# Second weights prepared beside the first FFN block, own positions for the first four chunks, and the second bias added to the residual rows by GpSimd

**Trace summary.** The page is one execution under the profiler, slowest core; times in us unless marked ns, Lnnn a source line. Parts: engine busy times, 40 slices in busy tenths (PEclk is TensorE's granted clock), DMA queues, the critical chain, the costliest instruction groups (busy, mean ns, idle before and its releaser), DMA issues.

```text
span 1898.7 us, 31275 instructions
## 1 busy us (share of the span) xinstructions
PE 1814.9 (96%) x10917; PEld 1394.7 (73%) x10917; DVE 1395.4 (73%) x2849; ACT 1156.6 (61%) x2004; POOL 1031.5 (54%) x930
## 2 busy tenths in 40 slices
PE   5789999999999999999999999999999999999998
PEld 3677777777777777777777777777777777777776
DVE  4656777868777787877778687787878778777654
ACT  4444666657566665756666575665656566565654
POOL 2434565555556555555655555565555556555554
PEclk9768999999999999999999999999999999999999
DMA  6621121221212122131212113121121312111110
GB/s 194 186 78 51 56 73 62 73 67 45 95 47 83 56 66 80 40 100 57 73 56 78 68 40 100 45 80 61 53 93 40 100 45 67 61 45 63 45 45 23
DMA packets 99888, 132.46 MB, mean 70 GB/s; under 512 B 11426, under 2 KB 44258, under 8 KB 99732
## 3 DMA queue, kind: packets, MB, share of 16 engines
q1 hardware_dynamic: 99732, 130.47, 21.3%
HBM read 96.89 MB, written 33.55 MB: 69 GB/s over the span
## 4 chain that ended last, share of the span: by engine, by line
PE 73%; DVE 9%; issue 7%; POOL 6%; ACT 3%; DVEq 1%; DMA 1%; SPq 0%; POOLq 0%; ACTq 0%
PE zpsum L924 29%; PE ypsum L907 22%; PE bank L1072 5%; PE bank L1035 3%; PE bank L1059 3%; PE bank L1049 2%; POOL ylo L409 2%; POOL ybuf L420 2%; DVE ybuf L698 2%; PE bank L978 2%; PE zpsum L922 1%; PE bank L1009 1%; PE bank L957 1%; PE bank L963 1%; PE bank L1000 1%
## 5 line engine op out<-in xcount | busy, mean ns | idle before, releaser
L409 POOL TENSOR_TENSOR ylo<-ybuf,yhi 128x512 fp32r<-128x512 f32 x256 | 345.2, 1349 | 445.1 <-ACT yhi L502 442.8
L907 PE MATMUL ypsum<-hhi,w 128*128 128x512 f32 x1024 | 446.0, 436 | 30.6 <-DVE vhalf L687 24.0
L924 PE MATMUL zpsum<-w2h,yhi 128*128 128x512 f32 x1024 | 408.3, 399 | 2.4 <-POOL ylo L409 2.3
L907 PE MATMUL ypsum<-hlo,w 128*128 128x512 f32 x1024 | 402.7, 393 | 0.0
L924 PE MATMUL zpsum<-w2l,yhi 128*128 128x512 f32 x1024 | 400.8, 391 | 0.0
L924 PE MATMUL zpsum<-w2h,ylo 128*128 128x512 f32 x1024 | 400.5, 391 | 0.0
L488 ACT ACTIVATE ybuf<-ypsum,b1c,s1c 128x512 f32<-128x512 f32 x256 | 198.4, 775 | 310.7 <-PE ypsum L907 214.4
L420 POOL TENSOR_TENSOR ybuf<-ybuf,vhalf 128x512 f32<-128x512 f32 x256 | 329.3, 1286 | 105.6 <-DVE vhalf L687 102.7
L687 DVE SCALAR_TENSOR_TENSOR ybuf<-ypsum,s1c,ybuf 128x512 f32<-128x512 f32 x256 | 191.4, 748 | 174.4 <-PE ypsum L907 109.2
L907 PEld LDWEIGHTS ypsum<-hhi,w 128*128 128x128 f32 x1024 | 192.5, 188 | 125.9 <-DVE vhalf L687 34.6
L498 ACT ACTIVATE vhalf<-ypsum,s1c 128x512 f32<-128x512 f32 x256 | 176.0, 688 | 151.9 <-PE ypsum L907 149.9
(11 more groups left out here) (158 smaller groups left out, 2635.5 us busy)
## 6 DMA issues: line engine op xcount, KB each, us to landing
vaug<-in_ctx_dram SPq DMA_DIRECT2D x64, 256.0 KB, 3.3
xres<-in_x_dram SPq DMA_DIRECT2D x64, 256.0 KB, 2.6
resid_scratch<-xres SPq DMA_DIRECT2D x64, 256.0 KB, 2.0
rin<-resid_scratch SPq DMA_DIRECT2D x64, 256.0 KB, 4.6
out_dram<-rin SPq DMA_DIRECT2D x64, 256.0 KB, 3.2
xin<-in_x_dram SPq DMA_DIRECT2D x60, 256.0 KB, 3.0
cin<-in_ctx_dram SPq DMA_DIRECT2D x60, 256.0 KB, 2.7
early_x<-in_L_ffn_fc_q_dram SPq DMA_DIRECT2D x16, 256.0 KB, 5.4
```

What stands on the lines that cost most here:

```text
L409: pool.tensor_tensor(ylo[:, (u - 1) % YD, :], ybuf[:, (u - 1) % 2, :], yhi[:, (u - 1) % YD, :].bitcast(F32), ALU.subtract).then_inc(ylo_re ...
L907: last = pe.matmul(ypsum[k % 2][:, :], w1[:, k, j * P:(j + 1) * P], ht[:, n % 2, k, :], start=ht is hhi, stop=ht is hlo)
L924: last = pe.matmul(zpsum[m][:, :], yt, wt[:, j, :], start=False, stop=j == NJ - 1 and wt is w2h and yt.tensor is ylo[:, 0, :].tensor)
```

**Old kernel.**

- time, median of 3 runs: 1899.94 us (1898.17 to 1900.42)
- profiled execution, its time and its span: 1900.41 us, 1898.7 us
- TensorE matmuls (PE), busy: 1814.9 us, 96% of the span
- VectorE (DVE), busy: 1395.4 us, 73%
- ScalarE (ACT), busy: 1156.6 us, 61%
- GpSimd (POOL), busy: 1031.5 us, 54%
- PE busy from 400 to 1800 us: 1370.69 us of 1400 us
- granted TensorE clock, mean: 0.978 of full speed

**Computes.**

```python
# per sequence; _layernorm over the features
ifg = concatenate([q, k, v]); ig = ifg @ igate_w.T + igate_b; fg = ifg @ fgate_w.T + fgate_b
log_f = log_sigmoid(fg); cs = cumsum(log_f)
log_D = where(tril, cs[:, None] - cs[None, :], -inf) + ig[None, :]
D = exp(log_D - max(log_D)); C = (q k^T / sqrt(DH)) * D
h = (C / (maximum(|sum(C)|, exp(-max(log_D))) + EPS)) @ v
x = x + _layernorm(h) * ln_scale
# FFN; w = (w_int - 128) * scales, one scale per 128 rows and column
y = silu((_layernorm(x) * gamma + beta) @ w1 + fc1_bias)      # 512 -> 2048
out = x + 0.5 * (y @ w2 + fc2_bias)                           # 2048 -> 512
```

**Change tried.** The two-row bias matmul goes; the bias, halved, stays in SBUF as 128 equal rows (`b2h`), and GpSimd adds it to each chunk's residual row before the row is stored. The second weights are staged in `rin` instead of in a half of `early_c`, and their 16 pieces begin at position 74, one every five positions, so that most of them fall into the first FFN block; the first weights begin one slot later. Several positions of `STAGE` and `GATE` move by a few places, and the first four chunks and the first gate group get positions of their own. Waits are added where the new order needs them.

```diff
-    "T_act": (-4, 0), "exp": (0, 11), "hn": (1, 13), "r": (1, 14), "hhi": (2, 7),
+    "T_act": (-4, 0), "exp": (0, 11), "hn": (1, 13), "r": (1, 14), "hhi": (2, 6),
 
     "hlo": (2, 7), "hint": (0, 9), "weigh": (0, 14), "hout": (1, 4), "state": (1, 6), "h_stats": (1, 5),
-    "hs": (1, 5), "x1": (1, 8), "o_stats": (1, 9), "coef": (1, 12), "x_stats": (-5, 8), "q_norm": (-5, 12),
-
-    "norm": (1, 4), "h_rstd": (1, 7), "rstd": (1, 10), "kg": (1, 0), "decay": (0, 8), "mask": (0, 13),
-
-    "x_in": (-5, 0), "c_in": (-5, 4), "v_in": (0, 9), "x_res": (0, 15), "res": (1, 14),
+    "hs": (1, 7), "x1": (1, 8), "o_stats": (1, 9), "coef": (1, 12), "x_stats": (-5, 8), "q_norm": (-5, 12),
+
+    "norm": (1, 4), "b2": (1, 14), "h_rstd": (1, 6), "rstd": (1, 10), "kg": (1, 0), "decay": (0, 8), "mask": (0, 11),
+
+    "x_in": (-6, 15), "c_in": (-5, 6), "v_in": (0, 9), "x_res": (1, 2), "res": (1, 14),
 }
 
 GATE = {
-    "G1": (-1, 2), "G1_act": (-1, 2), "G2": (-1, 8), "G2_act": (-1, 9), "lf": (-1, 9), "cum": (-1, 9),
-    "gmax": (-1, 14), "nm": (-1, 13), "side_a": (-1, 14), "side_b": (0, 1), "side_c": (0, 1), "exps": (0, 3),
+    "G1": (-1, 2), "G1_act": (-1, 2), "G2": (-1, 8), "G2_act": (-1, 9), "lf": (-1, 10), "cum": (-1, 11),
+    "gmax": (-1, 14), "nm": (-1, 13), "side_a": (-1, 14), "side_b": (0, 0), "side_c": (0, 2), "exps": (0, 3),
     "fl": (0, 4), "rside": (0, 7), "ET": (0, 8), "fac": (0, 7),
 }
+
+FIRST = {
+    "h": 16, "upd": 18, "hT": 36, "inter": 10, "arg": 6, "score": 14, "exp": 9, "hn": 33, "r": 31, "hhi": 39,
+    "hlo": 39, "hint": 10, "weigh": 10, "hout": 18, "state": 21, "h_stats": 22, "hs": 22, "x1": 25, "o_stats": 25,
+    "coef": 26, "norm": 21, "h_rstd": 23, "kg": 19, "decay": 8, "mask": 9, "v_in": 5, "x_res": 16, "res": 32,
+    "b2": 29,
+}
+FIRST_GATE = {
+    "G1": -13, "G1_act": -10, "G2": -10, "G2_act": -10, "lf": -7, "cum": -4, "gmax": -2, "nm": -5, "side_a": -2,
+    "side_b": 1, "side_c": 3, "exps": 2, "fl": 1, "rside": 4, "ET": 3, "fac": 6,
+}
+FIRSTS = 4
+
+
+W1_SLOT, W2_POS, SHIFT_SLOT = 0, 74, 4
...
-        b2hl = sb("b2hl", [P, D], F32R)
-        ones2 = sb("ones2", [P, 1], F32R)
+        b2h = sb("b2h", [P, D])
...
+        def place(stage, c):
+
+            if 0 <= c < FIRSTS and stage in FIRST:
+                return FIRST[stage] + POS * c
+            off, p = STAGE[stage]
+            return POS * (c + off) + p
+
+        at_pos = {stage: {place(stage, c): c for c in range(NS)} for stage in STAGE}
+
         def due(stage, s, pos):
 
-            off, p = STAGE[stage]
-            return s - off if p == pos and is_chunk(s - off) else -1
+            return at_pos[stage].get(POS * s + pos, -1)
+
+        def gate_place(step, n):
+            if n == 0 and step in FIRST_GATE:
+                return FIRST_GATE[step]
+            off, p = GATE[step]
+            return POS * (SIDE * n + off) + p
+
+        gate_at = {step: {gate_place(step, n): n for n in range(NB)} for step in GATE}
...
-            i = KT * (s + 1) + (pos - 4) // 2
+            i = KT * (s - W1_SLOT) + (pos - 4) // 2
             return (i,) if pos in (4, 6, 8, 10) and 0 <= i < NJ else ()
 
         def w2_due(s, pos, shift):
 
-            k = pos - 3 - shift
-            i = 3 * (s + 1) + k // 5
-            return (i,) if k % 5 == 0 and 0 <= k <= 10 and 0 <= i < NJ and s >= -1 else ()
+            i, k = divmod(POS * s + pos - shift - W2_POS, 5)
+            return (i,) if k == 0 and 0 <= i < NJ else ()
 
         def stage1(i):
             return early_x[:, 1, i % KT, :]
 
         def stage2(i, k):
-            return early_c[:, 1, 2 * (i % 2) + k, :]
+            return rin[:, 2 * (i % 2) + k, :]
...
-            sp.dma_start(xres[0:2, :], b2.rearrange("(o d) -> o d", o=1).broadcast_to([2, D])).then_inc(l_const, 16)
+            sp.dma_start(b2h[:, :], b2.rearrange("(o d) -> o d", o=1).broadcast_to([P, D])).then_inc(l_const, 16)
...
-                        wait(sp, s_["r_a"], c + 1)
+                        wait(sp, s_["r_ready"], c + 1)
...
-                        if c == 0:
-                            sp.wait_ge(c_bias, 1)
...
+                        if n == 0:
+                            sp.wait_ge(w_lo, NJ)
...
+                    c = due("b2", s, pos)
+                    if c >= 0:
+                        if c == 0:
+                            pool.wait_ge(c_bias, 1)
+                        wait(pool, s_["r_a"], c + 1)
+                        pool.tensor_tensor(xres[:, :], xres[:, :], b2h[:, :], ALU.add).then_inc(s_["r_ready"], 1)
...
-                dve.tensor_scalar(b2hl[0:2, :], xres[0:2, :], 2.0, None, ALU.mult)
-                dve.tensor_copy(ones2[0:2, :], cmask[0:2, 1:2])
-                dve.drain()
-                dve.scalar_tensor_tensor(out=b2t, in0=xres[0:2, :], scalar=2.0, in1=b2hl[0:2, :].bitcast(F32),
-                                         op0=ALU.mult, op1=ALU.subtract)
-                dve.drain()
-                dve.tensor_scalar(b2hl[0:2, :], b2hl[0:2, :].bitcast(F32), ident[0:2, 0:1], None, ALU.mult)
-                dve.drain()
-                dve.scalar_tensor_tensor(out=b2hl[0:2, :], in0=b2t, scalar=ident[0:2, 1:2], in1=b2hl[0:2, :].bitcast(F32),
-                                         op0=ALU.mult, op1=ALU.add)
+                dve.tensor_scalar(b2h[:, :], b2h[:, :], 0.5, None, ALU.mult)
...
-                        if c == SIDE:
-                            dve.wait_ge(w_lo, NJ)
...
-                if j == 0:
-                    pe.matmul(zpsum[m][:, :], ones2[0:2, :].broadcast_to([2, P]), b2hl[0:2, :], start=True, stop=False)
                 for yt, wt in ((yhi[:, u % YD, ms], w2h), (yhi[:, u % YD, ms], w2l), (ylo[:, u % YD, ms], w2h)):
-                    last = pe.matmul(zpsum[m][:, :], yt, wt[:, j, :], start=False,
+                    last = pe.matmul(zpsum[m][:, :], yt, wt[:, j, :], start=j == 0 and wt is w2h and yt.tensor is yhi[:, 0, :].tensor,
...
+                        wait(pe, s_["h_evac"], past("h", s, pos, "G1"))
...
+                        wait(pe, s_["d_raw"], past("arg", s, pos, "G2"))
...
+                        wait(pe, s_["g_part"], gates_past("G1", s, pos, "hT"))
...
+                        wait(pe, s_["hint_ready"], past("inter", s, pos, "score"))
...
+                        wait(pe, s_["g_evac"], gates_past("G2", s, pos, "score"))
```

More of the change, by code:

```diff
@@ L197, in build @@
                  "h_psum sum_ready nrm_a nrm_b rec_ready h_evac h_ready upd_psum state_ready "
-                 "h_mv h_eps h_rstd hs_ready x1_ready o_mv o_eps r_coef r_a "
+                 "h_mv h_eps h_rstd hs_ready x1_ready o_mv o_eps r_coef r_a r_ready "
                  "hn_ready hT_psum").split()
@@ L218, in is_chunk @@
             return 0 <= s < NS
-        def due(stage, s, pos):
-            off, p = STAGE[stage]
-            return s - off if p == pos and is_chunk(s - off) else -1
+        def place(stage, c):
[4 more added lines that the diff above has]
+        at_pos = {stage: {place(stage, c): c for c in range(NS)} for stage in STAGE}
+        def due(stage, s, pos):
+            return at_pos[stage].get(POS * s + pos, -1)
[5 more added lines that the diff above has]
+        gate_at = {step: {gate_place(step, n): n for n in range(NB)} for step in GATE}
         def gate_due(step, s, pos):
-            off, p = GATE[step]
-            return (s - off) // SIDE if p == pos and is_chunk(s - off) and (s - off) % SIDE == 0 else -1
+            return gate_at[step].get(POS * s + pos, -1)
         order = "T G1 G2 hT upd ET inter arg score h".split()
@@ L235, in past @@
         def past(stage, s, pos, at):
-            off, p = STAGE[stage]
-            return min(max(s - off + before(p, stage, pos, at), 0), NS)
+            return sum(before(place(stage, c), stage, POS * s + pos, at) for c in range(NS))
         def gates_past(step, s, pos, at):
-            off, p = GATE[step]
-            return min(max((s - off + before(p, step, pos, at) + SIDE - 1) // SIDE, 0), NB)
+            return sum(before(gate_place(step, n), step, POS * s + pos, at) for n in range(NB))
         def is_unit(u):
@@ L638, in gate_bias @@
                 dve.wait_ge(l_const, 64)
-                b2t = dmat[0:2, 0, :, :].rearrange("p r t -> p (r t)")
-                dve.tensor_scalar(b2hl[0:2, :], xres[0:2, :], 2.0, None, ALU.mult)
-                dve.tensor_copy(ones2[0:2, :], cmask[0:2, 1:2])
-                dve.drain()
-                dve.scalar_tensor_tensor(out=b2t, in0=xres[0:2, :], scalar=2.0, in1=b2hl[0:2, :].bitcast(F32),
-                                         op0=ALU.mult, op1=ALU.subtract)
-                dve.drain()
-                dve.tensor_scalar(b2hl[0:2, :], b2hl[0:2, :].bitcast(F32), ident[0:2, 0:1], None, ALU.mult)
-                dve.drain()
-                dve.scalar_tensor_tensor(out=b2hl[0:2, :], in0=b2t, scalar=ident[0:2, 1:2], in1=b2hl[0:2, :].bitcast(F32),
-                                         op0=ALU.mult, op1=ALU.add)
```

(5 more changed lines are left out.)

**Forecast.** The prediction took TensorE to bound the steady state and summed 1900 - 28 (bias matmuls) - 24 (start) + 6 (first-block stalls) - 3 (shifted VectorE steps) = 1851 us, range 1828 to 1878 us.

**After the run.** Run time went down by 1.7%.

The changed kernel takes 1867.21 us (median of 4 runs, 1863.95 to 1873.27), against 1899.32 us for the kernel before, timed beside it: a ratio of 0.9831, with a 95% interval from 0.9819 to 0.9843. That is 32 us or 1.7% less, clear of the noise; the prediction was 1851 us, 1828 to 1878 us.

What follows compares the result with a forecast made beforehand.

Steps and rivals of the forecast that it cites:

- The bias matmuls: Steady state, TensorE: removing the two-row bias matmul of every output tile, 64 of 490 ns, was counted as 28 us gained.
- GpSimd's additions: Steady state: 64 additions of 128x512 on GpSimd, about 1.29 us each, 82 us in all, were charged nothing.
- The moved steady steps: Steady state: shifted VectorE steps (layer norm, gate scans) may take 3 us off TensorE's waits for VectorE's partial sums.
- The start: Before the first FFN matmul: 16 us from new chunk positions plus 8 us from the second weights leaving, 24 us gained.
- their own positions: First four chunks: weighting placed ahead of the previous chunk's coefficients and next query's norm, 4 us per chunk, 16 us.
- the second weights' leaving: Start: VectorE and GpSimd lose 16 pieces of weight work each, and a 5.05 us scales transfer goes; 8 us gained.
- Stalls in the first block: First FFN block: the returning weight work, 20.4 us of GpSimd and 12.0 us of VectorE, was allowed 6 us of stalls.
- The strongest way to the slow side: GpSimd's new addition delays the FFN addition, 51 us over 64 chunks; first block loses 20 us; about 1919 us; slower 0.04.

**Why the prediction was right in its direction and too high in its gain.**

The forecast was faster, 1851 us, within 1828 to 1878 us; 1867.21 us was measured. **The main cause of the gain is the removed bias matmul.** With only that matmul put back into the changed kernel, it took 1904.17 us, 37 us more and 4 us more than the kernel before. Left out of the kernel before, alone, it brought 25 us (1900.24 to 1874.97 us). It counts in full only with the moved steady steps: with these back at their old positions the whole change brought 7 us (1900.29 to 1892.99 us). The prediction's terms, one by one:

- *The bias matmuls, 28 us.* The mechanism was right, that TensorE bounds the steady state and gets this time back; the size was not: they are worth 37 us in the changed kernel. The prediction took the record of 490 ns for the price and shaved it, since ends are modelled. The price is read from the starts: a round of TensorE with a bias matmul takes 1.78 us, without it 1.14 us, so 0.64 us each and 41 us for 64. Its weight load, and that of the matmul behind it, are not pulled under the matmul in front (0.37 and 0.24 us idle before them).

- *GpSimd's additions, nothing.* Right within the noise for the changed kernel: without them it took 1863.00 us, 4.2 us less, with intervals that overlap. Whether they would be free at the old positions too, no run shows by itself. With the additions and the steady positions of before the kernel took 1892.99 us, 18 us more than the kernel before without its bias matmul and without additions. Those two kernels differ in the start and in the places of the loads too; from the first output tile to the last, which the start does not touch, it is 107.4 against 106.35 us per block, 16 of the 18 us.

- *The moved steady steps (layer norm, mask, gate scans), 3 us.* This term was mis-sized most: putting them back cost 26 us (1867.21 to 1892.99 us). The prediction looked only at the waits that the kernel before showed, and did not ask what the old places would cost in the timing of the changed kernel. The trace points to the layer-norm step of VectorE at position 5. It takes 0.74 us, and mostly 1.6 us or more when it starts inside a subtraction of GpSimd: 12 of 50 times in the kernel before, 24 with only the bias matmul gone, 37 with the whole change but the old positions. It stands there ahead of a partial sum and of the output addition, for which TensorE's weight loads waited 69.6 us in 1400 us instead of 46.3 us at the new positions. Which of the moved steps brings how much was not tried one by one, so the layer norm as the cause is argued from the trace and not shown.

- *The start, 24 us.* The first FFN matmul came 13.8 us earlier (157.0 to 143.2 us). The prediction gave 4 us to each of four chunks for their own positions, 16 us in all; without these positions the first FFN matmul came 4.0 us later, and the time of the kernel (1867.78 us) did not change measurably. The step that failed was to count a shorter wait per chunk to the end. The first three of the four intervals are 7.9 us shorter with the own positions (51.0 against 58.9 us), but the last is 3.1 us longer (29.5 against 26.3 us): it is full of matmuls, TensorE being busy for 28.5 of its 29.5 us at a granted clock of half its full speed (1.2 of 2.4 GHz), and 14 more of them fall into it. For the second weights' leaving the prediction had 8 us; with them back in the start alone, the first FFN matmul came 10.9 us later.

- *Stalls in the first block, 6 us.* They were 9.5 us: with the second weights back in the start the first block took 118.8 us instead of 128.3 us. With that, taking the weights into the first block is a wash; the kernel with them in the start took 1866.71 us.

So the start as a whole brought about 5 us (13.8 us earlier, 8.7 us given back in the first block), and the other 30 us of the profiled span came in steady state, 2.0 us in each of 15 blocks. The forecast had 18 us for the start and 31 us for the steady state: what made it too high is the start. That the 31 us came out so near is in part luck, as its terms missed by amounts that cancel. Step by step the medians are 25 us less without the bias matmul (1874.97 us), 18 us more with all the rest of the change but the moved steady steps (1892.99 us), and 26 us less with these (1867.21 us). The strongest way to the slow side, the FFN addition held up behind the new one on GpSimd, did not come: the 15 blocks after the first got shorter, and leaving that addition out did not shorten them further.

On the Trainium skill: its page "TensorE: Matmul & The Clock Gate", section "Why this matters for your kernels", says that a single matmul of 32 rows takes the time of one of 128. No run here has 32 rows in that place, but with two rows this case's traces differ: 0.64 us against 0.23 us between full ones. The same page, section "The mechanism", says that a weight load is pulled ahead of running matmuls when it hits row groups that do not conflict, or the background buffer; the 0.37 and 0.24 us of idle time before the loads fit a load that was not pulled ahead, though which condition failed no run shows.

**What to carry to other kernels.**

Price a small matmul in a dense stream by the distance of the starts around it, with and without it, not by its own record: taking 64 bias matmuls from TensorE, to an engine with room, brought more than their busy time here (37 against 31 us). When the main engine gets faster and work moves to a second one, look again at the order on the third: steps that were harmless before may now collide. Here the same change brought 7 us with the old steady positions and 32 us with the new ones. Preparation that leaves the start for the first busy block is gone only if that block's engines have room at the moments when the main one waits for them.

**What the runs showed of the hardware that was not expected.**

- A two-row matmul of 512 columns between full ones costs 0.64 us of TensorE, where a full one costs 0.23 us; its record lasts 0.49 us.
- A VectorE step with both tensors in SBUF (the layer-norm step of 128x512) took 0.74 us when it started ahead of a GpSimd subtraction (38 of 50 times in the kernel before) and 1.61 or 1.62 us when it started inside one (12 of 50), while a step of the same size with one input in PSUM (the output addition) stayed between 0.65 and 0.69 us in every kernel, also the 24 times in each of the kernels before and after that it started inside that subtraction. The Trainium skill's page "SBUF — State Buffer", section "SBUF: two separate sides", says that VectorE with two SBUF inputs and a GpSimd operation that reads SBUF exclude one another for the whole instruction; the trace agrees: with 0.42 us of a GpSimd step left (the changed kernel) the layer-norm step took 0.97 us, with 1.06 us left (the old positions) 1.61 us, and each ended 0.55 us after the GpSimd step did.
